# Four convolution layers beside a weight stream: all row groups in one product, a fifth wave, layers inside a slot

**Profile.** How to read it: one execution, slowest core, us unless ns; L and a number is a source line. 1 busy time by engine, 2 the same in 40 slices (tenths; PEclk the granted TensorE clock), 3 DMA queues, 4 the chain that set the end, 5 groups by cost and what they waited for, 6 DMA issues and landing times.

```text
span 791.6 us, 11654 instructions
## 1 busy us (share of the span) xinstructions
PE 661.2 (84%) x4644; PEld 488.1 (62%) x4644; DVE 463.0 (58%) x668; ACT 391.0 (49%) x654; POOL 269.1 (34%) x231
## 2 busy tenths in 40 slices
PE   5896999998955588878789988989989988998983
PEld 3773874663522255555577777777767777777770
DVE  5630000491301022223253899999999999999996
ACT  1300000330000010111122899999999999999994
POOL 1000000000026000000011666776776677677662
PEclk9999999999986899999999999999999999999996
DMA  9999999999999999999920000000000000000001
GB/s 348 427 406 402 422 410 421 431 407 421 427 362 415 427 427 426 426 429 426 393 105 1 0 1 2 0 0 0 0 0 0 0 0 0 0 0 0 0 0 53
DMA packets 20804, 166.57 MB, mean 210 GB/s; under 512 B 1824, under 2 KB 1952, under 8 KB 11424
## 3 DMA queue, kind: packets, MB, share of 16 engines
q1 hardware_dynamic: 19552, 164.30, 50.4%
q10 hardware_dynamic: 672, 1.41, 0.5%
q0 software_dynamic: 544, 0.33, 0.2%
HBM read 164.99 MB, written 1.05 MB: 210 GB/s over the span
## 4 chain that ended last, share of the span: by engine, by line
DMA 32%; PE 30%; ACT 16%; DVE 16%; issue 5%; POOL 1%; DVEq 0%; POOLq 0%; ACTq 0%; SPq 0%
DMA ring<-wout_w 19%; PE bank L548 10%; PE bank L359 6%; PE bank L419 4%; PE bank L474 3%; DMA ring<-wv_w 3%; PE bank L373 3%; DMA ring<-wv_p 3%; DMA ring<-wout_p 3%; DMA ring<-wqk_p 3%; DVE ring L820 3%; ACT ring L1000 3%; DVE ring L807 2%; ACT ring L996 2%; ACT bank L987 2%
## 5 line engine op out<-in xcount | busy, mean ns | idle before, releaser
L548 PE MATMUL bank<-u_parts,vmr 128*128 128x480 f32 x1360 | 305.3, 382 | 38.6 <-DVE ring L820 37.6
L548 PEld LDWEIGHTS bank<-u_parts,vmr 128*128 128x128 f32 x1360 | 252.7, 188 | 91.3 <-DVE ring L820 52.9
L373 PE MATMUL bank<-ring,small 128*32 128x256 f32 x1152 | 79.7, 426 | 36.0 <-DMA ring<-wout_w 32.1
L1086 POOL TENSOR_TENSOR ring<-ring 128x480 f32<-128x480 f32 x40 | 49.1, 1228 | 99.5 <-DVE reg_a L850 77.1
L373 PEld LDWEIGHTS bank<-ring,small 128*32 128x32 f32 x1152 | 37.9, 120 | 72.0 <-DMA ring<-wout_w 32.0
L373 PE MATMUL bank<-ring,xw 128*32 128x256 f32 x1024 | 62.3, 402 | 17.1 <-DMA ring<-wv_w 17.1
L784 DVE STREAM_TRANSPOSE reg_b<-bank 128x256 f32<-128x256 f32 x16 | 7.2, 450 | 109.7 <-PE bank L373 109.7
L942 ACT ACTIVATE reg_e<-xa 32x384 f32<-32x384 f32 (+9 forms) x16 | 8.3, 522 | 112.7 <-DVE xa L787 83.8
L671 DVE SCALAR_TENSOR_TENSOR reg_a<-bank,prm 128x512 f32<-128x512 f32 x4 | 2.8, 692 | 102.9 <-PE bank L426 102.9
L359 PE MATMUL bank<-reg_a,ring 128*128 128x256 f32 x256 | 57.9, 389 | 5.7 <-ACT reg_a L896 3.4
L373 PEld LDWEIGHTS bank<-ring,xw 128*32 128x32 f32 x1024 | 33.7, 115 | 43.8 <-DMA ring<-wv_w 20.8
(11 more groups left out here) (186 smaller groups left out, 1020.7 us busy)
## 6 DMA issues: line engine op xcount, KB each, us to landing
ring<-wv_w SPq DMA_DIRECT2D x32, 2048.0 KB, 22.9
ring<-wout_w SPq DMA_DIRECT2D x30, 2048.0 KB, 36.9
ring<-wqk_p SPq DMA_DIRECT2D x4, 2048.0 KB, 19.8
ring<-wqk_w SPq DMA_DIRECT2D x4, 2048.0 KB, 20.0
ring<-wv_p SPq DMA_DIRECT2D x2, 2048.0 KB, 20.6
ring<-wout_p SPq DMA_DIRECT2D x2, 2048.0 KB, 23.5
ring<-wout_w SPq DMA_DIRECT2D x4, 1024.0 KB, 35.0
ring<-vmats SPq DMA_DIRECT2D x1, 1664.0 KB, 6.2
```

The source lines that it names most:

```text
L373: ins = te.matmul(bank[32 * j:32 * j + 32, b_, n0:n0 + 256], lhs(c), slot[k % NSLOT][:, c, 256 * j:256 * j + 256], start=start and c == 0, ...
L548: last = te.matmul(dst[:, 0:NF], mat(m, first), p3[:, 2 + off:S + off, :], start=(high and n == 0), stop=(not high and n == len(terms) - 1))
L1086: p.tensor_tensor(abs_[n], ab[n][:, 0:NF], ab[n][:, NF:2 * NF], ALU.add).then_inc(po["absum"], 1)
```

**Timings so far.**

| what | value |
|---|---|
| median of three runs | 792.9 us |
| profiled execution, its own time | 793.43 us |
| span of the profiled execution | 791.6 us |
| TensorE busy | 661.2 us (84%) |
| VectorE busy | 463.0 us (58%) |
| ScalarE busy | 391.0 us (49%) |
| GpSimd busy | 269.1 us (34%) |
| DMA | 166.57 MB; queues busy in the first half of the span, idle after it |

**Computes.**

```python
x = _L0_conv_ref(x, ...)          # attention; its last product is  _merge(wf) @ Wout_w
# _L1_conv_ref and _L2_conv_ref, each:
out = _conv2d_same(x, w1, b1)
out = jax.nn.relu(out)
out = _conv2d_same(out, w2, b2)
x = out + x
# _L3_conv_ref: ten times
ux, uy, uxx, uxy, uyy = _derivs(u)          # clipped to +-10
K = jnp.clip((uxx * uyy - uxy * uxy) / ((1 + ux*ux + uy*uy)**2 + EPS), -5.0, 5.0)
H = jnp.clip(..., -5.0, 5.0)
diff = jnp.clip(alpha * K + beta * H, -1.0, 1.0)
u = u + 0.01 * diff
u = jnp.pad(u[:, :, 1:-1, 1:-1], ((0, 0), (0, 0), (1, 1), (1, 1)), mode='edge')
out = 0.7 * u + 0.3 * x
```

**Patch.** The four waves of eight columns become five: three of eight columns and two of four (`EDGES`), the weights of the last four slots being reordered on the host to match. Each layer's band product covers all four row groups in one matmul into one PSUM bank (two banks take turns by layer), and its evacuation is one instruction; halo products go from four to two. Layers run in the middle of a slot's products (`CONV_INSIDE`) or after it (`CONV_AFTER`). The first half of the chunk layout moves from after slot 15 to after slot 14, and the high and low parts of that half are made ahead of time. The stencil matrices are loaded straight into their place by a DMA that GpSimd issues, without the copy. In the flow, the last clip uses one limit per instruction, `(dif - mid) min DT`, then `max(-DT)` while adding, and two setup instructions go. The edge product reads u without waiting for the padding; the last chunk is finished and stored in two parts, and the border columns are scaled by an instruction of their own.

```diff
-WAVES = S // WB
+EDGES = (0, 8, 16, 24, 28, 32)
+SLOTS_OF = (4, 8, 12, 14, 16)
+WAVES = len(SLOTS_OF)
...
 def columns(w, layer):
 
-    return (0 if w == 0 else WB * w - 1 - layer), (S if w == WAVES - 1 else WB * (w + 1) - 1 - layer)
-
-
-def convs_after(s):
-
-    if s == NO - 1:
-        return [(WAVES - 1, layer) for layer in range(NCONV)]
-    return [(w, s - G + 1 - G * w) for w in range(WAVES - 1) if 0 <= s - G + 1 - G * w < NCONV]
+    return (0 if w == 0 else EDGES[w] - 1 - layer), (S if w == WAVES - 1 else EDGES[w + 1] - 1 - layer)
+
+
+CONV_INSIDE = {4: (0, 0), 5: (0, 1), 6: (0, 2), 7: (0, 3), 8: (1, 0), 9: (1, 1), 10: (1, 2), 11: (1, 3),
+               12: (2, 1), 13: (2, 3), 14: (3, 1), 15: (3, 3)}
+CONV_AFTER = {11: [(2, 0)], 12: [(2, 2)], 13: [(3, 0)], 14: [(3, 2)], 15: [(4, layer) for layer in range(NCONV)]}
+CONV_ORDER = [c for s_ in range(NO) for c in ([CONV_INSIDE[s_]] if s_ in CONV_INSIDE else []) + CONV_AFTER.get(s_, [])]
+assert CONV_ORDER == [(w, layer) for w in range(WAVES) for layer in range(NCONV)]
...
+def chunk_bank(x, half):
+
+
+    return 4 + x if half or x < NCH - 1 else 2
...
-            sp.dma_start(vm, vmats).then_inc(ld_vm, 16)
-            sp.dma_start(edge_m, edge).then_inc(ld_vm, 16)
+            sp.dma_start(edge_m, edge).then_inc(ld_edge, 16)
 
             for x in range(NCH):
-                sp.wait_ge(ve["fin"], x + 1)
-                sp.dma_start(out[x * P:(x + 1) * P, :], x3[:, x, :]).then_inc(st_out, 16)
-            sp.wait_ge(st_out, 16 * NCH)
+                for n, (a_, b_) in enumerate(parts(x)):
+                    sp.wait_ge(ve["fin"], 2 * (x + n + 1))
+                    at_ = slice(0 if a_ == 2 else (a_ - 1) * B, ROW if b_ == S else (b_ - 1) * B)
+                    sp.dma_start(out[x * P:(x + 1) * P, at_], x3[:, x, at_]).then_inc(st_out, 16)
+            sp.wait_ge(st_out, 16 * (NCH + 1))
...
+                    if inside and c == (KC // NPIECE if pieces else KC // 2):
+                        conv(*inside)
...
-                out_ = lambda g: bank[:, g, 0:(b_ - a_) * B]
-                for g in range(G):
-
-                    if layer % 2:
-                        te.wait_ge(ac["conv"], pairs_done(w, layer - 1, g // 2))
-                    elif layer:
-                        te.wait_ge(ve["conv"], pairs_done(w, layer - 1, g // 2))
-                    elif w:
-                        te.wait_ge(ve["conv"], pairs_done(w - 1, NCONV - 1, g // 2))
-                    for dw in range(3):
-                        te.matmul(out_(g), bands[:, layer * 3 + dw, C:C + P],
-                                  src[:, g, a_ + dw:b_ + dw, :], start=(dw == 0), stop=False)
+                n = (b_ - a_) * B
+                out_ = lambda g0, g1: bank[:, layer % 2, g0 * n:g1 * n]
+                if layer == 0:
+                    te.wait_ge(ve["stage"], SLOTS_OF[w])
+                    if w:
+                        te.wait_ge(ac["conv"], conv_done(w - 1, NCONV - 2))
+                elif layer % 2:
+                    te.wait_ge(ac["conv"], conv_done(w, layer - 1))
+                    if layer == 1 and w:
+                        te.wait_ge(ve["conv"], conv_done(w - 1, NCONV - 1))
+                else:
+                    te.wait_ge(ve["conv"], conv_done(w, layer - 1))
+                for dw in range(3):
+                    te.matmul(out_(0, G), bands[:, layer * 3 + dw, C:C + P], src[:, :, a_ + dw:b_ + dw, :],
+                              start=(dw == 0), stop=False, skip_group_check=True)
                 te.wait_ge(ac["halo"], 2 * (w * NCONV + layer + 1))
                 te.wait_ge(ve["halo"], 4 * (w * NCONV + layer + 1))
-                for g in range(G):
-                    te.matmul(out_(g), hmats[0:6 * C, layer + (NCONV if g == G - 1 else 0), :], halo[0:6 * C, g, a_ * B:b_ * B],
-                              start=False, stop=True).then_inc(pe["conv"], 1)
+
+                te.matmul(out_(0, G - 1), hmats[0:6 * C, layer, :], halo[0:6 * C, 0:G - 1, a_ * B:b_ * B],
+                          start=False, stop=True, skip_group_check=True)
+                te.matmul(out_(G - 1, G), hmats[0:6 * C, layer + NCONV, :], halo[0:6 * C, G - 1, a_ * B:b_ * B],
+                          start=False, stop=True, skip_group_check=True).then_inc(pe["conv"], 1)
...
-                te.matmul(bank[:, EDGE_BANK[x], :], edge_m, u_in(x), start=True, stop=True).then_inc(pe["edge"], 1)
+                te.wait_ge(ve["u"], SLOTS - NCH + x + 1)
+                for n, (a_, b_) in enumerate(parts(x)):
+                    te.matmul(bank[:, EDGE_BANK[x] + n, 0:(b_ - a_) * B], edge_m, u[x][:, a_ * B:b_ * B],
+                              start=True, stop=True).then_inc(pe["edge"], 1)
...
+                v.wait_ge(pe["conv"], w * NCONV + layer + 1)
+                xv = xa4[:, :, 1 + a_:1 + b_, :]
+                v.scalar_tensor_tensor(
+                    xv, bank[:, layer % 2, 0:G * (b_ - a_) * B].rearrange("p (g w b) -> p g w b", g=G, b=B),
+                    par("conv_b")[:, layer:layer + 1], xv, ALU.add, ALU.add).then_inc(ve["conv"], 1)
...
+                if i < G - 1:
+                    xv = xa4[:, m, 1 + WB * i:1 + WB * (i + 1), :]
+                    got = tr.rearrange("p (w b) -> p w b", b=2 * B)[:, :, 0:B]
+                else:
+                    c0 = EDGES[3 + m // 2]
+                    xv = xa4[:, m % 2 * 2:m % 2 * 2 + 2, 1 + c0:1 + c0 + WB // 2, :]
+                    got = tr.rearrange("p (g w b) -> p g w b", g=2, b=2 * B)[:, :, :, 0:B]
+                v.tensor_tensor(xv, xv, got, ALU.add).then_inc(ve["stage"], 1)
+                for w, layer in CONV_AFTER.get(s_, ()):
+                    halo_and_conv(w, layer)
...
-                v.tensor_scalar(dif, dif, high_lim, low_lim, ALU.min, ALU.max).then_inc(ve["clipd"], 1)
+                v.tensor_scalar(dif, dif, mid, DT, ALU.subtract, ALU.min).then_inc(ve["clipd"], 1)
 
                 v.wait_ge(ve["clipd"], k - 1)
                 if first and k - 1 <= NCH:
                     v.wait_ge(ac["x3"], k - 1)
                 inner = u[c][:, 2 * B:S * B]
-                v.scalar_tensor_tensor(inner, dif, mid, inner, ALU.subtract, ALU.add).then_inc(ve["u"], 1)
+                v.scalar_tensor_tensor(inner, dif, -DT, inner, ALU.max, ALU.add).then_inc(ve["u"], 1)
...
+            def finish(x):
+
+                v.wait_ge(ac["x3"], x + 1)
+                x3c = x3[:, x, :].rearrange("p (w b) -> p w b", b=B)
+                for n, (a_, b_) in enumerate(parts(x)):
+                    v.wait_ge(pe["edge"], x + n + 1)
+                    got = bank[:, EDGE_BANK[x] + n, 0:(b_ - a_) * B].rearrange("p (w b) -> p w b", b=B)
+                    inner = x3c[:, a_ - 1:b_ - 1, :]
+                    v.scalar_tensor_tensor(inner, got, 0.7, inner, ALU.mult, ALU.add).then_inc(ve["fin"], 1)
+                    w0, w1 = (0 if a_ == 2 else S - 1), (S if b_ == S else 1)
+                    step, from_ = max(w1 - w0 - 1, 1), (b_ - a_ - 1 if a_ > 2 else 0)
+                    rim = x3c[:, w0:w1:step, :]
+                    v.scalar_tensor_tensor(rim, got[:, from_::max(b_ - a_ - 1, 1), :] if w1 - w0 > 1 else got[:, from_:from_ + 1, :], 0.7,
+                                           rim, ALU.mult, ALU.add).then_inc(ve["fin"], 1)
...
+                if (w, layer) == (WAVES - 1, NCONV - 1):
+
+                    a.wait_ge(pe["slot_used"], U_ALL)
+                    a.wait_ge(ac["u_in"], NCH)
+                    for x in range(NCH):
+                        a.activation(u_hi[x][:, FIRST], u[x][:, FIRST], ACT.Copy).then_inc(ac["hi_first"], 1)
...
+                a.wait_ge(pe["conv"], w * NCONV + layer + 1)
+                a.activation(xb4[:, :, 1 + a_:1 + b_, :],
+                             bank[:, layer % 2, 0:G * (b_ - a_) * B].rearrange("p (g w b) -> p g w b", g=G, b=B),
+                             ACT.Relu, bias=par("conv_b")[:, layer:layer + 1]).then_inc(ac["conv"], 1)
...
-            p.wait_ge(ld_vm, 32)
-            p.tensor_copy(vmr[:, :], vm).then_inc(po["vm"], 1)
+            p.wait_ge(pe["slot_used"], U_ALL)
+            p.dma_start(vmr[:, :], vmats).then_inc(ld_vm, 16)
+            p.wait_ge(ac["hi_first"], NCH)
+            p.wait_ge(ac["halo"], 2 * WAVES * NCONV)
+            p.wait_ge(ve["halo"], 4 * WAVES * NCONV)
+            for x in range(NCH):
+                p.tensor_tensor(u_lo[x][:, FIRST], u[x][:, FIRST], u_hi[x][:, FIRST].bitcast(F32),
+                                ALU.subtract).then_inc(po["lo_first"], 1)
```

More of the change, by code:

```diff
@@ L85, in halo_rows, with parts, conv_done @@
         copy(halo[dw * QUAD:dw * QUAD + C, 0:G - 1, at], cols(slice(0, C), 1, G, dw)).then_inc(halo_sem, 1)
-def pairs_done(w, layer, h):
-    return (w * NCONV // 2 + layer // 2) * 2 + h + 1
+def parts(x):
+    return [(2, S)] if x < NCH - 1 else [(2, S // 2 + 1), (S // 2 + 1, S)]
+def chunk_bank(x, half):
+    return 4 + x if half or x < NCH - 1 else 2
+def conv_done(w, layer):
+    return w * NCONV // 2 + layer // 2 + 1
```

(73 more changed lines are left out.)

22 lines of the change are left out of this document (9 added, 13 removed).

**Effect.** The edit saved 1.1% of the run time.

The kernel after takes 784.96 us (median of four runs, 784.13 to 785.53) against 794.07 us before (four runs, 789.88 to 798.36). The ratio is 0.9891 with a 95% interval of 0.9858 to 0.9924, so it is faster by 9.1 us. The profiled execution took 785.12 us with a span of 783.3 us, against 793.43 and 791.6 us.

The account below looks back on a forecast made before the run. The weight stream bounds until 398.5 us, VectorE (busy 341 of 357 us) after 429.2; the change acts on the 30.7 us between. Gains of 9.8, 0.8 and 0.4 us take 792.9 to 781.9, setup and clip to 781.5 us; range 776 to 786.

Parts of the forecast that it names:

- The four layers: Last wave's layers after the last weights: 24.4 us become about 14.6 us by column scaling, a gain of 9.8 us.
- The layers' end to the flow: From the last layer to the stencil products: 4.4 us become about 3.6, as only half of u is split; 0.8 us.
- the end of the kernel: After the flow: padding goes and the 2.05 us edge product is halved before VectorE starts, against more instructions; 0.4 us.
- The clip: Flow on VectorE: number of instructions left alone; setup and clip may give a fraction more, 781.5 instead of 781.9 us.
- The layers inside the slots: Convolution layers between weight products: no cost in the sum, because TensorE waits for weights in these slots already.
- the way in which the prediction thought that it could fail: Twelve slots: TensorE held by halo copies, stream starves, about 1 us lost each, about 794 us; unlikely, 0.02 for slower.
- The start of the stretch: End of the weight stream: it sets the pace until 398.5 us, with no change to that time in the sum.

**Why the prediction was right in its sum and wrong in three of its terms.**

The prediction was 781.5 us with a range of 776 to 786, a gain of 11.4 us on 792.9; measured were 784.96 us against 794.07, a gain of 9.1 us. The main cause is the one that it named: the convolution layers that run alone after the last weights. They took 24.42 us before and 15.26 us after, 9.16 us less. About 6 us of that go with the narrower wave and its joined products; 1.74 us with a wait that is gone, for halo copies that took 3.62 us while GpSimd cast the stencil matrices (the wider ones of the next layer took 1.06 us); and 1.4 us with a lower granted clock in the one profiled execution before, which the change did not bring about as far as the runs show (the old kernel with only the new clip had 23.02 us of layers). A run with the early half wave (the fourth of the five) put back behind the last slot, and half of the chunk layout with it, had 26.46 us of layers there and took 793.34 us, as long as the kernel before.

That the sum came out was in part luck, because terms that the prediction lacked or mis-sized cancelled. With the old clip alone put back, the changed kernel took 789.09 us, which is outside the range; a gain in the clip that was not foreseen made up for a lateness that was not foreseen either.

- **The four layers.** Estimated by columns at 3.0, 3.2, 4.0 and 4.4 us, 14.6 us together; measured 3.10, 3.59, 4.02 and 4.55 us, 15.26 us. Scaling by columns with the serial parts kept (halo copies, halo product, evacuation) came within 0.7 us.
- **The layers' end to the flow, and the end of the kernel.** Estimated gains of 0.8 us up to the stencil products and 0.4 us at the end. From the layers' end to where the flow's stencil products start to run in one row it was 4.36 us before and 2.82 us after; but before, four such products had already run ahead of that point, and VectorE's first clip, which starts the flow, came only 0.68 us sooner. The end gained 0.67 us.
- **The clip, mis-sized.** The prediction said that the change leaves the number of VectorE's instructions in the flow alone, and gave setup and clip together a fraction of a microsecond. The number was the same; the length was not. The two instructions went from 530 to 471 ns and from 719 to 659 ns, 0.119 us in each of 40 slots on the engine that is busy 341 of 357 us there, and the flow fell by 4.39 us. The old clip put back into the changed kernel made it 4.1 us slower (789.09 us), and the new clip alone in the old kernel made that 0.46% faster. About four tenths of the gain come from these two lines. The kernel before already had the sign of it, though with other operands: 719 ns for the instruction that reads such a limit and 646 to 652 ns for two of the same size with constants.
- **The layers inside the slots, a missing term.** The prediction gave the layers between the weight products no cost, and held one unlikely, because TensorE waits for weights in these slots already. That is so while a slot carries one layer. Slots 11 to 14 carry two each, and the row ahead of the last slot's products also has 1.93 us of chunk layout: TensorE waited last for weights at 356 us and then had work until 406.16 us but for 1.7 us of waits for VectorE, and ended 3.4 us behind the landing of the last weights. The stream did not starve, which was the way in which the prediction thought that it could fail: it moved 426 GB/s between 360 and 380 us, against 424 before. TensorE itself came late. With two layers moved behind the last slot, the lateness was 0, and the layers took 5.16 us more; with the layout moved, it was 1.5 us. With two thirds of the band products of the third and fourth wave left out, the row became 4.2 us shorter for 10.3 us of products, since TensorE then waited 4.8 us for VectorE's halo copies instead of 0.8 us and its clock fell for a time. So the whole order of layers, halo waits and layout ahead of the last products sets the lateness; how it divides between products and waits stays open.
- **The start of the stretch, taken as fixed.** The sum let the weights land at the same time. In the two profiled executions the last packet came at 397.8 and 401.0 us. TensorE's granted clock at 20 to 40 us, in code that both share, averaged 1.00 in one and 0.83 in the other, that is partly 1.2 and partly 2.4 GHz, and the stream lost about 1 MB right after. The Trainium skill, page "TensorE: Matmul & The Clock Gate", section "What's actually happening", says that the clock has two levels set by how busy the engine was; the trace agrees as far as the same 32 records took 9.87 us in one execution and 7.14 us in the other. Eight profiled kernels with that same first stage had the last packet between 397.8 and 401.9 us; the two with a clock of 1.00 there had the two earliest. How much of the measured 9.1 us this spread adds or takes is not settled, because only profiled executions show it.

Summed over the two profiled executions: 3.2 and 3.4 us lost ahead of the last wave; 9.16, 0.68, 4.39 and 0.67 us gained from there on; 8.3 us in all, as the spans say. The whole change measured 9.1 us on the medians.

Not tried alone were the products over four row groups at once, the direct load of the stencil matrices, which takes away the cast and the 1.74 us wait in the second layer, and the early high and low parts, which lie in the stage that gained 0.68 us.

**What to carry to other kernels.**

When a pipeline leaves a serial tail after its last transfer, cut the last piece of work smaller and hide the rest under the stream: here 11.2 us of layers and layout went under it, at the price of 3.4 us. Then count what the in-order engine has queued ahead of the last transfer's work, its waits on other engines included; an engine that idles in each slot on average can still come late at the end, and work that is not needed yet (the 1.93 us layout) should stand behind. On the engine that sets a loop's pace, look at the form of the operands as well as at the number of instructions: a constant in the instruction was cheaper than the same limit read from a tile.

**What the runs showed of the hardware.**

- A scalar operand read from a one-column tile cost VectorE about 60 ns an instruction, at 480 columns: two such operands against one took 530 and 471 ns in the clip, one against none took 719 and 659 ns in the update of u. The means over 40 slots agree within 1 ns in the two kernels with each form. The operations changed with the operands; among five instructions of the second kind and this size, each with other operations, the two with a scalar from a tile took 719 ns and the three with constants 646 to 659 ns. For the clip no run separates the two. The Trainium skill, page "VectorE: DVE Perf Modes", section "Scalar operands", says that a scalar is either a constant in the instruction or an operand read per partition; the runs show what the second form costs here, the 60 ns above.
- One product over four row groups was hardly cheaper than four: a wide layer, from its first band product to the first product that follows it, took 3.91 us before (370.89 to 374.80 us) and 3.64 us after (370.20 to 373.84 us), with 10 matmul records in place of 32. The columns of the band products were the same in both.
- Less work on TensorE did not make its stretch shorter in proportion: with band products cut from 2.84 to 1.12 us in four layers and from 1.56 to 0.70 us in four more (10.3 us in all), the stretch became 4.2 us shorter. In that kernel the granted clock was 0.83 from 386 to 396 us, among the thinned layers, where a group of 32 records took 3.20 instead of 1.93 us; it was 0.83 from 356 to 366 us too, ahead of them and behind a wait of 2.35 us for weights. The kernel with all products had 1.00 from 356 to 407 us.
